# An eight-core attention and ternary feed-forward layer: attention product moved into the feed-forward loop, ternary weights made under the key stage

## The diff under test

Seven things change together.

- The attention product is no stage of its own. The loop does it per tile, as f_res, two tiles behind, right ahead of f_down; the bf16 transposed tile comes back from memory (sxnT, written by a_spill) and x is loaded again (z_load). sacc and sxiT are gone.
- Norm output, maximum and rounding of the rows for the feed-forward part move from the query stage into the loop: x_load, x_norm, x_quant and x_trans for tile t + 1 stand between the groups of tile t (tile 0's stand in the weight product).
- In the query stage GpSimd makes the bf16 tile straight from x; there is one transpose and one copy per tile.
- The ternary blocks of w_gate and w_up are made in the key stage, two per item: GpSimd rounds, ScalarE takes the sign. The first 8 sums of w_down go to the key stage's end, the other 24 into the weight product; the 32 ternary blocks of w_down stay in the first two tiles of the loop.
- Scaled key and value blocks are made one per item (later, do_later). The blocks of the second sequence's value are still made in a row.
- The casting loads of Wk, Wv, Wr are issued one per item; Wq is loaded as f32 for the weight product in one piece of buffers (wqf).
- LAG is 2 instead of 3, and the buffers lie elsewhere.

```diff
     def a_norm(t):
...
+        POOL(lambda g: g.tensor_scalar(rs[t], rstd[c], SC, 0.0, ALU.mult, ALU.add),
+             r=[rstd_b[c]], w=[rs_b[t]])
+        POOL(lambda g: g.tensor_scalar(nb[t], mv[c][:, 0:1], rs[t], -1.0, ALU.mult, ALU.mult),
+             r=[mv_b[c], rs_b[t]], w=[nb_b[t]])
+        POOL(lambda g: g.tensor_scalar(xn16[d], X, rs[t], nb[t], ALU.mult, ALU.add),
+             r=[Xb, rs_b[t], nb_b[t]], w=[xn16_b[d]])
...
+        def step(self, n, ahead):
+            for _ in range(n):
...
+                self.load(self.nd + ahead)
...
+                if kind == "S":
...
+                    ACT(lambda e, s=s, k=k: e.activation(s, s, AF.Abs,
+                                                         accum_out=wsum[:, k:k + 1]),
+                        r=[sb_], w=[sb_, wsum_b[k]])
+                else:
+                    o(self.eng, lambda v, s=s, wi=wi: v.tensor_scalar(
+                        s, s, winv[wi], R32, ALU.mult, ALU.add),
+                      reads=[sb_, winv_bl[wi]], writes=[sb_])
...
+                    ACT(lambda e, s=s, W=W, blk=blk: e.activation(
+                        W[blk], s, AF.Sign, bias=nr32, saturate=False),
+                        r=[sb_, nr32_b], w=[Wb[blk]])
...
+    second = Stream(jobs, [(0, stgB)], "gpsimd")
...
     for i in range(NI + 4):
...
+        if i < NT:
+            sums.step(1, 7)
         if 0 <= i - 3 < NI:
             s_max(i - 3)
             s_exp(i - 3)
...
         if i < NT:
-            a_quant(i)
...
+            sums.step(1, 7)
+        if 0 <= i - 2 < NT:
+            a_spill(i - 2)
+        do_later(1)
+        if 4 <= i < 4 + KD:
+            DMA("gpsimd", wk[i - 4], rows(wk_h, i - 4), w=[wk_b[i - 4]])
+        if NT + 4 <= i < NT + 4 + KD:
+            k = i - NT - 4
+            DMA("gpsimd", wvT[k], rows(wvT_h, k), w=[wvT_b[k]])
...
+        if i == NT + 1:
+            mean(0)
+            mean(1)
+            second.load(5)
+        if i >= NT + 2:
+            second.step(3 if i >= NI + 2 - NWB else 2, 5)
...
+        last.step(2 if j % 2 else 1, 5)
+        if j == 10:
+            x_load(0)
+            x_load(1)
+        if j == 12:
+            x_norm(0)
+            x_quant(0)
+        if j == 14:
+            x_trans(0)
...
-    for t in range(NT):
-        p, j = t % 2, t % 4
-        if t + 3 < NT:
-            d_load(t + 3)
-        M, Mb = mm_[t // NTB]
-        PE(lambda te, p=p, t=t, M=M: mm16(te, PQ[p], tok(t), lambda k: M[k]),
-           r=[xnT_b[t]] + Mb, w=PQ_b[p])
...
-        t_drip(2, 4)
...
+    third = Stream([("T", 2, n) for n in range(32)], [(0, stgF0), (16, stgF1)], "vector")
...
+    def f_res(t):
...
+                    i = te.matmul(PQ[0][:, h * 512:(h + 1) * 512],
+                                  fxn[z][:, k * 128:(k + 1) * 128],
+                                  M[k][:, h * 512:(h + 1) * 512],
+                                  start=(k == 0), stop=(k == KD - 1))
...
+        DVE(lambda v: v.scalar_tensor_tensor(za[z], PQ[0], ISC, za[z], ALU.mult, ALU.add),
+            r=PQ_b[0] + [za_b[z]], w=[za_b[z]])
...
                 if 1 <= jj <= 4 and s_ >= 1:
                     f_trans(s_ - 1, jj - 1)
+                if s_ + 1 < NT:
+                    if jj == 2:
+                        x_norm(s_ + 1)
+                    if jj == 4:
+                        x_quant(s_ + 1)
+                    if jj == 6:
+                        x_trans(s_ + 1)
                 if s_ < LAG:
-                    t_drip(2, 4)
+                    third.step(2, 4)
...
         if s_ >= LAG:
+            f_res(s_ - LAG)
             f_down(s_ - LAG)
```

More of the change, by code:

```diff
@@ L29 @@
 R32 = 12582912.0
-LAG = 3
+LAG = 2
 KB = 1024
@@ L188, in build_nc @@
     ones_b, ones_b_b = tab1("ones_b", 128, BF16)
[L189 to L193, removed]
+    rs, rs_b = tab("rs", 1, F32, NT)
+    nb, nb_b = tab("nb", 1, F32, NT)
+    cg, cg_b = tab("cg", 1, F32, NT)
+    cu, cu_b = tab("cu", 1, F32, NT)
+    cd, cd_b = tab("cd", 1, F32, NT)
     epsv, epsv_b = tab1("epsv", 1, F32)
@@ L248, in build_nc @@
[L248 to L271, removed]
+    xb, xb_b = sb("xb", D, F32, R0 + 16, nbuf=3)
@@ L373, in a_evac, with a_spill @@
-        DMA("gpsimd", rows(sxiT_h, t), xiTs[d], r=[xiTs_b[d]], w=[sxiT_b[t]])
+        P, Pb = PT2b[t % 2]
+        ACT(lambda s: s.copy(xnT[t], P), r=[Pb], w=[xnT_b[t]])
+    def a_spill(t):
+        DMA("gpsimd", rows(sxnT_h, t), xnT[t], r=[xnT_b[t]], w=[sxnT_b[t]])
     def mm16(te, out, lhsT, rhs):
@@ L420, in s_acc @@
             DVE(lambda v: v.tensor_copy(gqbc, PA), r=PA_b, w=[gqbc_b])
[L421 to L425, removed]
+            later.extend((key_w, bi, k) for k in range(KD))
         else:
@@ L470, in build_nc @@
         if i < NT:
-            a_quant(i)
[L472 to L490, removed]
-                sum_load(64 + n + 4, stgB, stgB_b, n + 4)
-            sum_do(64 + n, stgB, stgB_b, n)
@@ L493, in build_nc @@
-    mean(2)
-    def c_load(j):
-        DMA("sync", stgB[j % 8], rows(wq_h, j % KD), w=[stgB_b[j % 8]])
-    for j in range(4):
-        c_load(j)
+            sums.step(1, 7)
[7 more added lines that the diff above has]
+            DMA("gpsimd", wvT[k], rows(wvT_h, k), w=[wvT_b[k]])
+        if NT + 12 <= i < NT + 12 + KD:
+            k = i - NT - 12
+            DMA("gpsimd", wr[k], rows(wr_h, k), w=[wr_b[k]])
@@ new lines, in build_nc, with x_load @@
+        if i == NT + 1:
[4 more added lines that the diff above has]
+            second.step(3 if i >= NI + 2 - NWB else 2, 5)
+    assert second.nd == len(second.jobs)
+    last = Stream([("S", 2, n) for n in range(NWB, 32)], [(0, stgC0), (12, stgCx), (16, stgC1)], None)
+    last.load(4)
+    for k in range(KD):
+        DMA("sync", wqf[k], rows(wq_h, k), w=[wqf_b[k]])
+    do_later(KD)
+    def x_load(t):
+        DMA("sync", fx[t % 2], rows(x_h, t), w=[fx_b[t % 2]])
@@ L528, in t_load @@
-    def t_load(n):
-        wi, blk = second[n]
-        s, sb_ = slot(n)
-        DMA("sync", s, rows(srcs[wi], blk), w=[sb_])
-    def t_do(n):
-        wi, blk = second[n]
-        s, sb_ = slot(n)
-        W, Wb = tern[wi]
-        DVE(lambda v: v.tensor_scalar(s, s, winv[wi], R32, ALU.mult, ALU.add),
-            r=[sb_, winv_bl[wi]], w=[sb_])
-        ACT(lambda e: e.activation(W[blk], s, AF.Sign, bias=nr32, saturate=False),
-            r=[sb_, nr32_b], w=[Wb[blk]])
-    tl, td = [0], [0]
@@ L581, in z_load @@
+        if j == 10:
[6 more added lines that the diff above has]
+            x_trans(0)
+    assert last.nd == len(last.jobs)
+    mean(2)
+    third = Stream([("T", 2, n) for n in range(32)], [(0, stgF0), (16, stgF1)], "vector")
     def z_load(t):
-        DMA("sync", za[t % 3], rows(sacc_h, t), r=[sacc_b[t]], w=[za_b[t % 3]])
+        DMA("sync", za[t % 2], rows(x_h, t), w=[za_b[t % 2]])
+        DMA("sync", fxn[t % 2], rows(sxnT_h, t), r=[sxnT_b[t]], w=[fxn_b[t % 2]])
```

271 lines of the change are left out of this document (144 added, 127 removed).

## The program it belongs to

```
xn    = (x - mean(x)) / sqrt(var(x) + 1e-5)          # per row of 1024
query = xn @ Wq;  key = xn @ Wk;  value = xn @ Wv
gq    = sum_s(query * softmax(query / 32))           # one row per sequence
p     = gq * key
gk    = sum_s(p * softmax(p / 32))                   # one row per sequence
attn  = query + (gk * value) @ Wr
wt(w) = clip(round(w / m), -1, 1) * m,  m = mean(|w|) # ternary weight, one scale per matrix
aq(z) = round(z * 127 / max|z|) * max|z| / 127        # per row
ffn   = bitlinear(silu(bitlinear(xn, w_gate)) * bitlinear(xn, w_up), w_down)
        where bitlinear(z, w) = aq(z) @ wt(w).T       # 1024 -> 4096 -> 1024
y     = x + attn + ffn
```

## Baseline

| what | value |
|---|---|
| time, median of 3 runs (lowest, highest) | 2202.13 us (2199.18, 2205.97) |
| profiled execution: its time, its span | 2203.93 us, 2202.4 us |
| spans of the eight cores | 2191.1 to 2202.4 us |
| mean granted TensorE clock | 0.956 to 0.962 on all cores |
| busy share of the span: PE, DVE, ACT, POOL | 87%, 43%, 31%, 7% |
| moved | 219.91 MB, mean 100 GB/s |

### One profiled run, no edit

One profiled execution on the slowest core, in us unless ns is written; L12 is line 12 of the kernel. 1 busy time (PEld: TensorE's weight loads), 2 busy tenths in 40 slices (PEclk: granted clock), 3 DMA queues, 4 the chain that ended last, 5 costly groups with the idle time before them and its releaser, 6 DMA issues.

```text
span 2202.4 us, 27817 instructions; the slowest of 8 cores (2191.1 to 2202.4 us)
## 1 busy us (share of the span) xinstructions
PE 1905.6 (87%) x9638; PEld 887.6 (40%) x9638; DVE 946.3 (43%) x1383; ACT 692.7 (31%) x962; POOL 147.8 (7%) x293
## 2 busy tenths in 40 slices
PE   2665757899766467999999999999999999999997
PEld 1332323344322123444444444444444444444443
DVE  3777756553343345433433333333334333333330
ACT  3786863440233345222112211221221122122210
POOL 2222230000000000000000000000000000000000
PEclk9997888899989899999999999999999999999999
DMA  9775765333899953000100010000001000100001
GB/s 232 234 228 172 230 162 150 104 97 116 261 315 308 328 191 118 29 34 25 39 30 29 25 39 35 24 29 35 34 25 39 34 25 25 39 34 34 20 20 48
DMA packets 64906, 219.91 MB, mean 100 GB/s; under 512 B 7424, under 2 KB 7424, under 8 KB 64768
## 3 DMA queue, kind: packets, MB, share of 16 engines
q1 hardware_dynamic: 48384, 167.79, 24.3%
q0 software_dynamic: 16384, 50.34, 7.2%
HBM read 184.55 MB, written 41.94 MB: 103 GB/s over the span
## 4 chain that ended last, share of the span: by engine, by line
PE 67%; DMA 12%; DVE 10%; issue 5%; ACT 5%; POOL 1%; DVEq 0%; SPq 0%; ACTq 0%; POOLq 0%
PE PACC L643 20%; PE PQ L593 19%; PE PQ L595 19%; PE PQ L378 6%; DMA sacc<-xs 3%; DVE nmx L394 2%; DVE bst L332 2%; DMA sxiT<-xiTs 1%; ACT xn L344 1%; DVE amax L349 1%; PE PTH L629 1%; PE PTB L629 1%; DMA stgC<-wg 1%; DMA wr_s<-wr 1%; ACT wdt L539 1%
## 5 line engine op out<-in xcount | busy, mean ns | idle before, releaser
L593 PE MATMUL PQ<-wgt,fxi 128*128 128x512 fp8e4 x2048 | 778.1, 380 | 41.6 <-DVE fh L601 25.4
L595 PE MATMUL PQ<-wut,fxi 128*128 128x512 fp8e4 x2048 | 778.1, 380 | 0.0
L599 ACT ACTIVATE fg<-PQ,cg 128x512 f32<-128x512 f32 x256 | 175.4, 686 | 992.5 <-PE PQ L595 992.5
L643 PE MATMUL PACC<-wdt,fhT 128*128 128x512 fp8e4 x2048 | 447.2, 379 | 3.1 <-DVE za L648 3.1
L601 DVE SCALAR_TENSOR_TENSOR fh<-PQ,cu,fg 128x512 f32<-128x512 f32 x256 | 192.2, 751 | 586.4 <-ACT fg L599 586.4
L593 PEld LDWEIGHTS PQ<-wgt,fxi 128*128 128x128 bf16 x2048 | 200.7, 98 | 275.0 <-issue 50.4
L643 PEld LDWEIGHTS PACC<-wdt,fhT 128*128 128x128 bf16 x2048 | 200.2, 98 | 245.0 <-issue 4.0
L595 PEld LDWEIGHTS PQ<-wut,fxi 128*128 128x128 bf16 x2048 | 200.7, 98 | 226.7 <-issue 2.2
L378 PE MATMUL PQ<-wq_s,xnT 128*128 128x512 bf16 x512 | 142.2, 441 | 89.4 <-ACT xnT L371 89.4
L378 PE MATMUL PQ<-m,xnT 128*128 128x512 bf16 x512 | 132.3, 419 | 68.3 <-DVE xs L566 68.3
L604 DVE TENSOR_REDUCE hmx<-fh 128x1 f32<-128x512 f32 x256 | 175.5, 686 | 27.5 <-DVE fh L601 1.4
(11 more groups left out here) (86 smaller groups left out, 1245.6 us busy)
## 6 DMA issues: line engine op xcount, KB each, us to landing
xb<-x SPq DMA_DIRECT2D x32, 512.0 KB, 5.4
stgA<-wg SPq DMA_DIRECT2D x32, 512.0 KB, 8.7
stgA<-wu SPq DMA_DIRECT2D x32, 512.0 KB, 6.8
stgB<-wd SPq DMA_DIRECT2D x32, 512.0 KB, 3.6
xs<-x SPq DMA_DIRECT2D x32, 512.0 KB, 7.4
sacc<-xs POOLq DMA_DIRECT2D x32, 512.0 KB, 7.8
za<-sacc SPq DMA_DIRECT2D x32, 512.0 KB, 3.4
y<-za POOLq DMA_DIRECT2D x32, 512.0 KB, 2.9
```

Source lines behind the costliest of these rows:

```text
L593: te.matmul(g, lhsT, wg[c * KD + k][:, col:col + 512], start=(k == 0), stop=(k == KD - 1))
L595: i = te.matmul(u, lhsT, wu[c * KD + k][:, col:col + 512], start=(k == 0), stop=(k == KD - 1))
L599: ACT(lambda s: s.activation(fg[a], g, AF.Silu, scale=cg[:, t:t + 1]), r=[G, cg_b], w=[fg_b[a]])
L643: i = te.matmul(PA[:, h * 512:(h + 1) * 512], lhsT, wd[k][:, h * 512:(h + 1) * 512], start=(k == 0), stop=(k == 31))
```

## Timing with the edit

The edit saved 6.2% of the run time.

The changed kernel takes 2071.0 us (median of 4 runs) against 2203.5 us of the kernel before in the same job: ratio 0.9385 [0.9346, 0.9424]. Its profiled execution took 2064.75 us, span 2063.2 us on core 7; the sum was made for such an execution and came to 2051. In some executions some cores show a lower granted clock and run longer (one of the four, 2382.19 us, at 0.82 on cores 0 to 3; the median of the other three is 2064.75): the ratios leave such executions out, and where some of cores 4 to 7 were at 0.963 to 0.975 in a profile (the first, seventh and last experiment), cores 0 to 3 are read, which are at 0.980 and more.

A forecast was written before the change was run, and what follows sets the result against it. TensorE was taken to bound the loop, transfers the attention product, ScalarE the query stage. Query stage 231, key stage 191, weight product 72, loop 1556 and 1.5 around the span sum to 2051 us; own range 2010 to 2100, 8-in-10 range 2000 to 2110.

The forecast's parts named there:

- Attention product gone: Stage from 558 to 774.7 us goes, 216.7 us; its loads and roundings go under the key stage, 512 matmuls into the loop.
- Loop: Feed-forward loop: TensorE sets the pace, tiles 47.13 us instead of 43.23, first two 97, tail 45; together 1556 us.
- the cover: In the loop, new side steps stand a matmul group or more ahead of their users, so they were costed at nothing.
- Query stage: Stage ends at about 231 us instead of 311.5, set by 128 transfer units at 1.72 us each.
- the forecast's other end: Query stage: the two-engine loop at 5.5 us a tile from the start at 38 gives an end at 214.
- Rival 2: Query stage doesn't speed up, ScalarE's in-order list held by late blocks: 8.5 us a tile, end 311.5, time 2131; chance 0.11.
- Key stage: Stage takes 191 us against 174 before: two stalls go, but a slower pace of 5.4 to 6.0 us per item.
- The circle: Key stage: exp, GpSimd's reciprocal and roundings, Sign, next exp wait in turn; 5.4 us an item, 6.0 with a DMA issue.
- now one DMA and one block come per item: Key stage: spreading casting DMAs and scaled key blocks removes two stalls, 14.46 us behind GpSimd and one behind VectorE's 9.17.
- the stage's start: Key stage: last query tile's exp and product, a matmul group, accumulation, copy and maximum cost 11 us.
- Rival 1: Key stage follows its transfers, GpSimd and ScalarE running past each other: 151 instead of 191 us, time 2011; chance 0.10.
- Rival 3: Loop's side work makes engines wait in every tile, 5.24 us a group instead of 3.45: slower than before, 2480; chance 0.05.

The follow-up runs named there:

- first: Changed kernel with the key stage's Sign passes one item later and loads 4 blocks ahead instead of 5: 2039.5 us, ratio 0.9263.
- seventh: Changed kernel with the attention product left out of the loop, 16 matmuls and one VectorE pass per tile: one run, 1980.5 us.
- last experiment: Changed kernel with later Sign passes in key stage and first two loop tiles, and second-sequence key blocks scaled from PSUM, combined: 2005.9 us, ratio 0.9086.
- The doubled rounding: Changed kernel with maximum and rounding of the next tile's rows done twice on VectorE from the loop's third tile on: one run, 2087.8 us.
- The kernel with the PSUM operand: Changed kernel with second-sequence key blocks scaled from a PSUM copy of the global query, in two 512-column passes: ratio 0.934.

## Afterwards

### Why the prediction was right, and where its size was off

The profiled 2064.75 us lies in the forecast's own range, 2010 to 2100.

**Attention product gone: right.** No such stage is in the trace, its matmuls cost 110 us in the loop, and its rounding work lies under the key stage.

**Loop: right.** 1556.8 against 1556: tiles at 47.12 us, clock 1.00, TensorE busy for 1408.8 of 1410 us, the first two tiles 98.6 against 97. The doubled rounding says what the forecast had not worked out: the cover is 2.1 us. The forecast's opening words, that the loop is three quarters of the span, were off (774.7 to 2202.4 of 2202.4 us is 65%; three quarters it is only after the change), but no term uses them.

**Query stage: the number right, its reason half.** 229.6 against 231. Transfers at 304 GB/s were taken to set the whole stage; leaving out a quarter of them gained 14 us, not 55 (32 x 1.72), and ended the stage at 215.5, close to the forecast's other end, 5.5 us a tile and 214. Both limits are within some 15 us of each other: the loop of copy, matmul and transposes paces most items at 5.42 us, and the transfers add to it in one stretch. The sum knew only one of the two, so that it came within 2 us is partly luck. Rival 2 didn't happen: three steps are 8.4 to 9.0 us long, in the stretch where input tiles are late, not all 32.

**Key stage: the mechanism right, a term too small.** The circle was as forecast: 5.32 and 6.07 us against 5.4 and 6.0, and taking it apart gained 27 us. GpSimd's rounding was 1.12 us (median of 64), near the 1.04 that was taken; it is part of these items. What failed is the step that spread the scaled key blocks one per item and charged them nothing: "now one DMA and one block come per item". That holds as long as a block takes what it took in the earlier trace rows, 9.17 / 8 = 1.15 us, and fits beside the circle. With two GpSimd roundings beside it, it takes 3.40 instead of 1.23, with VectorE's maximum behind it, so the item takes 7.28 instead of 6.07: 8 x 1.2 = 9.7 us. The kernel with the PSUM operand took 9.1 us of this away without touching the order. Of the other 2 or 3 us, 2 are the stage's start: from 229.6 to the first key exp at 242.55 it is 13 us, where 11 were forecast.

**Rival 1** (lists run past each other, the key stage follows its transfers) didn't happen in the change, and the combined kernel goes near it, by an edit that makes the lists do so: 163 us at a share of 0.91 and 0.85, where 151 had been worked out. **Rival 3** didn't happen.

### What to carry to other kernels

When work is put onto an idle engine under a stage, go once round the lists: if each engine's next step stands behind one that waits for the engine before it, the item costs the whole circle, however idle all of them are, and moving the last step one item back opens it. And a duration read where its neighbours were quiet is a lower bound: before spreading an instruction over a stretch, look at what will run beside it and where its operands lie.

### What was unexpected of the hardware

- VectorE's pass with two SBUF inputs ended a full pass after both GpSimd roundings, 3.40 us for 1.23; in the query stage it kept its 1.23, and GpSimd's pass beside it took 1.96 for 1.19. With one operand in PSUM the same work beside the same roundings took 0.68 + 0.69 us.
- GpSimd's rounding of 128 x 1024 costs about the same whether it writes f32 (1.12 us) or bf16 (1.04 in the earlier trace rows), so the bytes written don't set its time.
- All eight cores together drew 293 to 319 GB/s each at DMA shares of 0.95 to 1.01 in the query stage (34 to 206 us).
